# Preparation of a selective scan by half tiles into double buffers, and the first scans beside the first convolution

## The edit

Preparation works on half tiles of 512 pixels. `us` and `de` have four instead of three buffers, so that both channel halves are double buffered; `xdf` holds one half tile, and its rows B and C are stored in two DMAs. For most windows the pieces of preparation stand four ticks apart, from ten ticks before the start of the preceding window on; the first window of each scan and windows 2 and 3 keep the old places. The room comes from `sd`, cut from 5632 to 4096 columns: the sum buffers share it with other buffers of the post part, whose x is now loaded once into `xb`. The scans begin when four of eight chunks of the first convolution are made; the rest of it is side work of the first windows.

```diff
+def late(w):
+    return w % STEPS == 0 or w in (2, 3)
+def prep_places(w):
+    return (8, 11, 2, 21) if late(w) else (-10, -6, 4, 14)
+HEAD = 4
+HEAD_RATE = 4
+HEAD_TICKS = PRE_GN + HEAD * MM // HEAD_RATE + 4
+def conv_tick(m, overlapped):
+    if overlapped:
+        return m
+    return m // HEAD_RATE if m < HEAD * MM else HEAD_TICKS - PRE_GN + m - HEAD * MM
+def follow(*sides):
+    for side in sides:
+        yield from side
...
-        us = sb("us", [CH, 3, T])
-        de = sb("de", [CH, 3, T])
-        xdf = sb("xdf", [XROWS, T])
+        us = sb("us", [CH, 4, T])
+        de = sb("de", [CH, 4, T])
+        xdf = sb("xdf", [XROWS, B])
...
-        sd = sb("sd", [128, 5632])
+        sd = sb("sd", [128, 4096])
...
         def half(h, w):
-            return 0 if h == 0 else 1 + w % 2
+            return 2 * (w % 2) + h
...
                     post_load(j, n, overlapped)
-                x = a["x"][b] if l == 0 else x_d[b]
+                load_x(done, a["x"][b] if l == 0 else x_d[b])
                 for tick in range(post_ticks(overlapped)):
                     for c in range(C8):
...
                         m = C8 * done.post + c
-                        if s == 2:
-                            after(sp, px_v, through(m, c, overlapped))
-                            after(sp, x_out, 16 * done.saves)
-                            after(sp, o_out, 16 * done.outs)
-                            arrived, _ = landed(m, c, xch_in, xcht_in, 16, overlapped)
-                            sp.dma_start(lane(c, overlapped).xch, x[:, B * c:B * (c + 1)]).then_inc(arrived, 16)
...
-                            post_load(j, 5 * c + RK + (s - 3) // 2, True)
-                        if overlapped and s in (12, 14, 16) and c + 1 < C8:
-                            post_load(j, 5 * (c + 1) + (s - 12) // 2, True)
+                            post_load(j, 5 * c + 3 + (s - 3) // 2, True)
+                        if overlapped and s in (12, 14, 31) and c + 1 < C8:
+                            post_load(j, 5 * (c + 1) + (12, 14, 31).index(s), True)
...
-            def store_c(w):
-                sp.wait_ge(xd_a, 2 * w + 2)
-                sp.dma_start(bc_d[w % 2], xdf[0:2 * NS, :]).then_inc(c_out, 16)
+            def store_c(hf, w):
+                sp.wait_ge(xd_a, 2 * w + hf + 1)
+                sp.dma_start(bc_d[w % 2, :, B * hf:B * (hf + 1)], xdf[0:2 * NS, :]).then_inc(c_out, 16)
...
                                  yst[64 * hf:64 * (hf + 1), :]).then_inc(y_out, 16)
-            run(beside(plan[0], stages, False))
+            head = beside(plan[0], stages, False)
+            for _ in range(HEAD_TICKS):
+                next(head)
             load_u(0)
-            store_c(0)
+            store_c(0, 0)
+            store_c(1, 0)
             for q in range(NQ - 1):
                 load_c(q, 0)
             load_group(0, 0)
+            load_u(1)
             for w in range(W):
...
                     side = beside(plan[w // STEPS + 1], stages, True)
+                    if w == 0:
+                        side = follow(head, side)
                 if w % STEPS == STEPS - 1:
                     run(side)
...
+                        if w + 1 < W and late(w + 1):
                             load_u(w + 1)
-                    if i == 6 and w + 2 < W and (w + 2) % STEPS:
+                    if i == 6 and w + 2 < W and not late(w + 2):
                         load_u(w + 2)
...
                         store_y(1, w)
                     if w + 1 < W:
-                        if i == 13:
-                            store_c(w + 1)
+                        if i == (8 if late(w + 1) else 0):
+                            store_c(0, w + 1)
+                        if i == (13 if late(w + 1) else 10):
+                            store_c(1, w + 1)
...
                     yield
-                rate = conv_rate(overlapped)
                 for tick in range(conv_ticks(overlapped)):
-                    for m in range(rate * tick, min(rate * (tick + 1), C8 * MM)):
+                    for m in range(C8 * MM):
+                        if conv_tick(m, overlapped) != tick:
+                            continue
...
                 mm.then_inc(red_p, 1)
+            def prepare_at(place, w):
+                if w < W:
+                    _, first, apart, second = prep_places(w)
+                    for hf, at in ((0, first), (1, second)):
+                        if place == at:
+                            x_dbl(hf, w)
+                        for r in range(2):
+                            if place == at + (1 + r) * apart:
+                                residue(r, hf, w)
+                        for h in range(2):
+                            if place == at + (3 + h) * apart:
+                                steps(h, hf, w)
             def prepare(w):
...
-            run(beside(plan[0], stages, False))
+            head = beside(plan[0], stages, False)
+            for _ in range(HEAD_TICKS):
+                next(head)
             prepare(0)
             fill(0)
+            for place in range(-10, 0):
+                prepare_at(place, 1)
             for w in range(W):
                 if w % STEPS == 0:
                     side = beside(plan[w // STEPS + 1], stages, True)
+                    if w == 0:
+                        side = follow(head, side)
...
                     for tick in (2 * i, 2 * i + 1):
-                        if w + 1 < W:
-                            for hf, t0 in ((0, 11), (1, 21)):
-                                if tick == t0:
-                                    x_dbl(hf, w + 1)
-                                if tick in (t0 + 2, t0 + 4):
-                                    residue((tick - t0) // 2 - 1, hf, w + 1)
-                                if tick in (t0 + 6, t0 + 8):
-                                    steps((tick - t0) // 2 - 3, hf, w + 1)
+                        prepare_at(tick, w + 1)
+                        prepare_at(tick - 2 * NT, w + 2)
...
             def gather(h, w):
                 s, k = w // STEPS, w % STEPS // NCH
                 act.wait_ge(ust_in[h], 16 * (w + 1))
-                G = NG * (w - 1) + 1 if h == 0 else NG * (w - 2) + 2
+                G = NG * (w - 2) + 1 + h
...
             def states_in(hf, w):
                 act.wait_ge(xd_p, 2 * w + hf + 1)
-                after(act, c_out, 16 * w)
-                after(act, z_p, 4 * w)
-                act.activation(xdf[:, B * hf:B * (hf + 1)], ps[0:XROWS, PB, :], ACT.Identity).then_inc(xd_a, 1)
+                after(act, c_out, 32 * w + 16 * hf)
+                after(act, z_p, 4 * w + 2 * hf)
+                act.activation(xdf[:, :], ps[0:XROWS, PB, :], ACT.Identity).then_inc(xd_a, 1)
...
             def keep_z(h, hf, w):
                 act.wait_ge(z_p, 4 * w + 2 * hf + h + 1)
-                G = NG * (w - 1) + 1 if h == 0 else NG * (w - 2) + 2
+                G = NG * (w - 2) + 1 + h
                 if G > 0:
                     act.wait_ge(dt_in[G % 2], 32 * (G // 2 + 1))
-                    act.wait_ge(du_g, 2 * (w - 1) + 1 if h == 0 else 2 * (w - 2) + 2)
+                    act.wait_ge(du_g, 2 * (w - 2) + h + 1)
                 act.activation(de[:, half(h, w), B * hf:B * (hf + 1)], ps[0:CH, PB, :], ACT.Identity).then_inc(z_a, 1)
...
                 ins.then_inc(ye_a, 1)
+            def prepare_at(place, w):
+                if w < W:
+                    gathers, first, apart, second = prep_places(w)
+                    late = apart // 2
+                    if place in (gathers, gathers + 1):
+                        gather(place - gathers, w)
+                    for hf, at in ((0, first + late), (1, second + late)):
+                        if place == at:
+                            states_in(hf, w)
+                        for r in range(3):
+                            if place == at + r * apart:
+                                split(r, hf, w)
+                        for h in range(2):
+                            if place == at + (3 + h) * apart:
+                                keep_z(h, hf, w)
+                    if place == 33:
+                        softplus(w)
...
                             dve.wait_ge(pj_p, m + 1)
-                            dve.wait_ge(*landed(m, c, xch_in, xcht_in, 16, overlapped))
-                            dve.tensor_tensor(chunk(c), rows(v.xch), rows(ps[0:CH, v.bank + 1, :]), ALU.add).then_inc(px_v, 1)
+                            dve.wait_ge(x_in, 16 * (before["post", j].loads + 1))
+                            dve.tensor_tensor(chunk(c), chunk(c), rows(ps[0:CH, v.bank + 1, :]), ALU.add).then_inc(px_v, 1)
```

More of the change, by code:

```diff
@@ L82, with __init__ @@
 class Lane:
-    def __init__(self, bank, sums, rest, attn):
+    def __init__(self, bank, gate, attn, at):
         half = "p (h t) -> p h t"
         self.bank = bank
[L88 to L91, removed]
+        self.zq = gate[0:CH, 0:1024].rearrange(half, h=2)
```

(91 more changed lines are left out.)

3 lines of the change are left out of this document (removed).

## The program it belongs to

```python
xi, z = split(gn(x) @ in_proj_w.T)                     # 96 -> 2 x 192 channels
xc = silu(depthwise_conv3x3(xi) + conv_b)
xs = orders(xc)                                        # K = 4 orders of the 4096 pixels
dts, Bs, Cs = split(einsum('bkdl,kcd->bkcl', xs, x_proj_w))   # 6 + 16 + 16 rows
delta = softplus(einsum('bkrl,kdr->bkdl', dts, dt_w) + dt_b)
h = exp(delta * A) * h + (delta * u) * B_t             # for each pixel, 192 channels x 16 states
y = sum(h * C_t) + Ds * xs                             # over states; the four orders put back and added
x = x + (layernorm(y) * silu(z)) @ out_proj_w.T
```

## Where the time went without the edit

| | |
|---|---|
| time, median of 3 runs | 12440.12 us (12431.32 to 12446.59) |
| the profiled execution, its own time | 12449.82 us |
| its span | 12448.0 us |
| PE busy | 9004.8 us (72%) |
| DVE busy | 10170.3 us (82%) |
| ACT busy | 7107.8 us (57%) |
| POOL busy | 9742.7 us (78%) |
| mean granted clock of PE, share of full speed | 0.72 |

### Its profile

One profiled execution on the slowest core, in us unless ns is written; L12 is line 12 of the kernel. 1 busy time (PEld: TensorE's weight loads), 2 busy tenths in 40 slices (PEclk: granted clock), 3 DMA queues, 4 the chain that ended last, 5 costly groups with the idle time before them and its releaser, 6 DMA issues.

```text
span 12448.0 us, 94226 instructions
## 1 busy us (share of the span) xinstructions
PE 9004.8 (72%) x26272; PEld 2245.0 (18%) x26272; DVE 10170.3 (82%) x6020; ACT 7107.8 (57%) x10794; POOL 9742.7 (78%) x4231
## 2 busy tenths in 40 slices
PE   6866677776778667768777777787677876777746
PEld 2211111211112111212112111122111221121212
DVE  2899987888878988888888888788888888888851
ACT  3655555564556555666555665566655665567725
POOL 1888877888778888878887887788887878888830
PEclk8955566875768567768677777787676976777656
DMA  3666678566766556556675668756676556655430
GB/s 81 143 124 130 131 139 139 136 132 133 146 135 144 124 145 151 143 117 147 143 153 134 127 139 147 141 127 141 126 144 137 141 124 145 149 139 123 118 99 5
DMA packets 1779400, 1630.39 MB, mean 131 GB/s; under 512 B 1322798, under 2 KB 1324112, under 8 KB 1778876
## 3 DMA queue, kind: packets, MB, share of 16 engines
q1 hardware_dynamic: 1778876, 1624.36, 60.0%
HBM read 624.25 MB, written 194.51 MB: 66 GB/s over the span
## 4 chain that ended last, share of the span: by engine, by line
PE 26%; issue 21%; DVE 17%; POOL 17%; ACT 9%; SPq 5%; DMA 4%; DVEq 0%; POOLq 0%; ACTq 0%
POOL pr L1526 10%; DVE hs L1453 7%; DVE ps L1438 7%; PE ps L965 4%; PE ps L769 4%; POOL dur L1534 3%; PE ps L952 3%; PE ps L943 3%; PE ps L800 3%; POOL us L1517 2%; SPq L675 2%; PE ps L927 2%; ACT dec L1206 2%; ACT ps L1206 1%; DVE hs L1449 1%
## 5 line engine op out<-in xcount | busy, mean ns | idle before, releaser
L1526 POOL TENSOR_TENSOR pr<-hs,crep 128x1024 f32<-128x1024 f32 x3072 | 7187.0, 2352 | 1771.0 <-DVE hs L1453 1117.5
L1453 DVE TENSOR_TENSOR_SCAN hs<-dec,carry,ps 128x1024 f32<-128x1024 f32 x1728 | 4054.6, 2346 | 228.0 <-POOL pr L1526 7.6
L1438 DVE TENSOR_TENSOR ps<-ps,dur 128x1024 f32<-128x1024 f32 x2304 | 2792.6, 1212 | 973.1 <-PE ps L952 769.2
L952 PE MATMUL ps<-sbc,selb 96*128 96x512 bf16 x4608 | 1872.5, 502 | 1745.8 <-DVE hs L1453 1190.6
L1206 ACT ACTIVATE dec<-dtr,ac 128x1024 f32<-128x1024 f32 x2304 | 2613.6, 1136 | 423.7 <-DVE hs L1453 415.5
L965 PE MATMUL ps<-pr,red 128*32 128x512 f32 x12288 | 2354.4, 850 | 110.9 <-POOL pr L1526 108.4
L1534 POOL TENSOR_TENSOR dur<-dur,brep 128x1024 f32<-128x1024 f32 x768 | 1806.7, 2353 | 166.7 <-DMA brep<-bc_d 106.9
L1213 ACT ACTIVATE carry<-hs 128x1 f32<-128x1 f32 x2304 | 459.1, 199 | 2557.7 <-DVE hs L1453 2243.3
L1449 DVE TENSOR_TENSOR_SCAN hs<-ps,carry,dur 128x1024 f32<-128x1024 f32 x576 | 1340.0, 2336 | 330.2 <-POOL dur L1534 231.8
L1453 DVE TENSOR_TENSOR_SCAN hs<-dec,zero,ps 128x1024 f32<-128x1024 f32 x576 | 1351.3, 2346 | 72.5 <-DVE ps L1438 1.5
L769 PE MATMUL ps<-xb,tapw 96*96 96x512 f32 x2304 | 1209.5, 639 | 38.6 <-ACT sd L1042 36.1
(11 more groups left out here) (222 smaller groups left out, 7036.5 us busy)
## 6 DMA issues: line engine op xcount, KB each, us to landing
dtr<-de SPq DMA_DIRECT2D x768, 512.0 KB, 7.8
dur<-us SPq DMA_DIRECT2D x768, 512.0 KB, 8.5
crep<-bc_d SPq DMA_DIRECT2D x512, 512.0 KB, 6.0
ust<-u_d SPq DMA_DIRECT2D x256, 384.0 KB, 6.2
y_d<-yst SPq DMA_DIRECT2D x768, 128.0 KB, 4.3
sd<-y_d SPq DMA_DIRECT2D x472, 192.0 KB, 5.3
brep<-bc_d SPq DMA_DIRECT2D x128, 512.0 KB, 7.3
u_d<-sd SPq DMA_DIRECT2D x64, 384.0 KB, 3.1
```

The source lines that it names most:

```text
L952: mm = pe.matmul(ps[:, SLOT + 2 * (n % RS) + hf, :], selb[:, i % GT // 2, :], sbc[:, w % 2, B * hf:B * (hf + 1)], start=True, stop=True)
L1438: dve.tensor_tensor(slot(n), slot(n), dur[:, 2 * (G % 2) + i % 2, :], ALU.mult).then_inc(bu_v, 1)
L1453: dve.tensor_tensor_scan(hs[:, n % RH, :], dec[:, others(n) % RD, :], slot(n), init, ALU.mult, ALU.add).then_inc(scan_v, 1)
L1526: pool.tensor_tensor(pr[:, n % RP, :], hs[:, n % RH, :], crep[:, q, :], ALU.mult).then_inc(prod_g, 1)
```

## Measured

Faster: a run takes 2.9% less time than it did.

The changed kernel takes 12070.91 us (median of 4 runs, 12060.41 to 12074.05), the kernel before 12435.72 us (median of 4 runs): ratio 0.9705, 95% interval 0.9688 to 0.9722. It is faster by 365 us, or 2.9%.

The account below looks back on a forecast made before the run. The prediction took DVE and POOL to pace the scans, PE and ACT mattering only where they answer late. From 12440 us it took 280 us for the windows and 60 us for the head: 12100 us, between 11930 and 12320 us.

Parts of the forecast that it names:

- What bounds the kernel: In the scans, DVE and POOL set the pace; PE and ACT answering late lose about 9 us a window.
- The sum for the windows: Over 128 windows, fewer PE waits take some 2.2 us a window off DVE's waits, about 280 us.
- the 9.2 us in view: DVE's waits a window in the scans: 693.4 us for PE's fills and 307.7 us for POOL's dur in 10000 us.
- The mechanism behind it: In preparation, four-tick spacing, earlier start and fourth buffer remove most PE waits for ACT (275.1 us residues, 179.9 us steps).
- The head: Before the scans, four convolution chunks moved beside them save 71 us, about 10 us comes back: 60 us gained.
- The way to the other side: Early gathers in ACT's queue wait for late ust loads, 2 us more in 118 windows: about 12620 us; slower, chance 0.07.

## Afterwards

### Why the prediction was right, and which step of it was not

The main cause of the gain (some 330 of the 365 us), as the runs show it: DVE needs a fill from PE for 18 of the 24 steps of a window, and PE works its queue in order. In the kernel before, the pieces that prepare the next window stood beside one window, two ticks apart, and PE waited at them for ACT while fills stood behind. The changed kernel starts them up to ten ticks before that window, and most of those waits go.

The clearest place is right after two steps in which POOL makes the scan's input. They last only 5.3 us together (steps 14 and 15 of 24, counted from 0), and the last pieces of the second half of the preparation stood ahead of the fill of step 16. In that stretch PE waited 2.35 us a window for ACT at these pieces before and 0.15 us after; DVE then stood 2.2 us before and 0.2 us after. Step 16 took 5.99 us before and 4.00 us after, against 3.6 us unhindered. With only the second half put back to its old place, step 16 took 5.96 us again and the kernel 12301 us, 170 us over the same kernel with both halves early (12131 us).

That is about half of the gain. Steps 8 to 12, beside which the first half and the start of the second stood, gave back 2.1 us a window, as much as step 16; DVE's wait for fills in them fell from 3.1 to 1.2 us. With all pieces at their old places and the rest of the change kept, the kernel took 12451 us. With the first half alone moved early it took 12301 us, and with both halves early and the pieces still two ticks apart 12131 us; so the first half is worth 150 us and the second 170 us.

With the whole row kept as dense as before and only moved six ticks earlier, step 16 took 4.00 us, but steps 8 and 9, behind the earlier pair of POOL's steps, rose by 1.7 us together, and the kernel took 12335 us. So the density of the pieces is not the cause by itself; it matters which fill stands behind them.

The Trainium skill, page "PSUM — Partial Sum Buffer", section "Engine vs sequencer instructions", says that matmuls start and complete in program order. The trace agrees: in the window read closely, the last piece started at 5028.44 us and the fill behind it at 5030.39 us, while DVE was waiting for the fill.

**What bounds the kernel.** The prediction said that DVE and POOL set the pace and that about 9 us a window are lost because PE and ACT answer late. Right: their busy times are unchanged to 13 us (10170.3 and 10157.8 us, 9742.7 and 9743.3 us), and all the gain came from waits.

**The sum for the windows.** The prediction expected 2.2 us a window, 280 us in all, from DVE's wait for fills. That wait fell from 693.4 to 390.4 us in 10000 us, which is 6.3 to 3.5 us a window, or 2.9 us; the 128 windows of the profiled executions took 323.8 us less, although the part of the convolution now beside the first of them costs some 27 us. The term was somewhat small; the 2.2 us was an assumed share of the wait, with no working behind it. DVE's wait for POOL's dur, the other part of the 9.2 us in view, did not move (307.7 and 331.8 us).

**The mechanism behind it.** This is the step that failed in part. The prediction named three things, pieces four ticks apart, an earlier start, and a fourth buffer that frees the gather of u, and put the gain on PE no longer standing for ACT at the residues (275.1 us) and at delta's pieces (179.9 us). The kind of wait was right: PE can issue no fill behind a piece that waits. But the three are not alike. With the buffers kept and all places old, the kernel took 12451 us, no less than before; with the gathers alone early 12441 us. With both halves early but still two ticks apart it took 12131 us, against 12071 us with the wider spacing too. So the earlier start is worth 320 us, the wider spacing 60 us, and freeing the gather nothing that can be measured. Nor do PE's waits cost alike: ahead of the multiply of step 8 it waited 2.5 us a window for ACT, mostly at residues, and DVE stood 0.9 us; ahead of that of step 16 it waited 2.35 us at delta's pieces, and DVE stood 2.2 us. What counts is how soon a fill is needed behind the piece. The prediction also counted only one of the two waits at delta's pieces; with that for ACT's copy (133.8 us) they come to 313.7 us, more than those at the residues.

**The head.** The prediction took four chunks at 17.8 us off the path and 10 us back for the first pieces of window 1, which made 60 us. The first scan does start 61.6 us earlier. But the prediction put what the other four chunks cost beside the first windows at nothing: with all eight chunks ahead of the scans, the first scan started 71.7 us later and the kernel took 12116 us, only 45 us more. With the 10 us taken off, which that kernel shows too (its first scan at 260.8 us against 250.7 us before), the head is worth some 35 us and not 60.

**What else it did not see.** In the first window of each scan but the first, step 13 takes 12.6 us against 3.7 before, some 62 us in seven windows. The trace shows the reason: x is now loaded in one DMA of 1536 KB ahead of other loads. SyncE's queue after, in one such window (start, duration of the issue):

```profile
7238.87 0.58 SPq L549 DMA_DIRECT2D xb<-in_x  x1
7239.57 10.78 SPq L697 DMA_DIRECT2D dtr<-de  x2
7250.40 6.64 SPq L702 DMA_DIRECT2D dur<-us  x2
7257.08 4.13 SPq L588 DMA_DIRECT2D sd<-y_d  x2
```

and before, at the same place:

```profile
7489.14 1.77 SPq L670 DMA_DIRECT2D dtr<-de  x2
7490.96 5.34 SPq L675 DMA_DIRECT2D dur<-us  x2
7496.42 2.49 SPq L578 DMA_DIRECT2D sd<-in_x  x1
7498.96 1.85 SPq L555 DMA_DIRECT2D sd<-y_d  x2
```

The two issues behind the load took 10.78 us instead of 1.77, the sum's load went out 52.1 instead of 43.5 us after the window's first scan, and PE and then DVE stood for it. In all seven of these windows the first issue behind the load took 6.1 to 10.1 us; an issue of that line takes 0.60 us in the median. The waits in the window shown:

```profile
7264.16 3.73 PE L836 MATMUL ps<-sd,eye 96*96 96x512 f32 x4 [13.15 <-DMA sd<-y_d]
...
7268.78 1.23 DVE L1501 TENSOR_TENSOR ps<-ps,dur 128x1024 f32<-128x1024 f32 x1 [12.17 <-PE ps L988]
```

The kernel with all places old and the new buffers shows the same (step 13 at 10.9 us, about 50 us in all); with some 20 us more in the first scan, beside the rest of the convolution, these are 70 of the 76 us by which its windows are slower than before. That the load is the cause was read from the trace and not tried by itself.

**The way to the other side.** The prediction feared that ACT, at the early gathers, would wait for loads of `ust` that come late, at 2 us more a window. This did not come: ACT waited 57.0 us for those loads before and 55.1 us after, in the 10000 us read.

That the time came out only 29 us from the one forecast is partly luck: the windows gave some 50 us more than forecast (330 of the 365 us), and the head some 25 us less. The windows' share itself is what is left of a larger gain, since the load of x took some 60 us that the prediction did not have.

### What to carry to other kernels

When helpers work beside a paced chain, look for the steps of the chain with the least slack and keep waiting pieces of the helper's queue away from just before what the chain needs next (here a fill right behind two short steps). A mean time for each step of the period, taken from the ends of the pacing instruction, shows where the chain loses time. Moving a row of pieces as a whole may only move the loss to another short step, as the row six ticks earlier did (2.1 us a window won at step 16, 1.7 us lost at steps 8 and 9), so all of them have to be looked at. A total of an engine's waits does not say which of them cost time: with the pieces early but two ticks apart, PE's wait at the residues was twice that of four ticks apart (75.2 against 38.8 us in 10000 us), and DVE's wait for fills hardly longer (415.1 against 390.4 us).

### What the runs showed of the hardware

One DMA of 1536 KB from HBM (13.4 us to landing) held up the issuing of the next ones on the same queue: two issues that took 1.77 us at the same place without it took 10.78 us right behind it. In all seven such windows the first issue behind the load took 6.1 to 10.1 us, against 0.60 us in the median of its line. The Trainium skill, page "DMA: Bandwidth & Descriptors", section "Queues, rings and completion order", says that each DMA engine consumes descriptors in ring order. That agrees with the later loads coming late; the trace shows besides that SyncE's issuing itself stood still.
